# Copies of turned rows split between two engines, expert loads waited for one by one, and three bias additions in one

## The edit

In wavelet attention ScalarE keeps the copies of q, and VectorE gets those of k; of the four second turnings of q in a round ScalarE copies the heads with an even number and VectorE the odd ones. Turning the rows of the next head is moved from the sixth to the second maximum of a head. TensorE waits for each head's q copy at that head's first exponential, instead of for all four at the first. In the experts' phase each expert's weights have a semaphore of their own, w2 is loaded expert by expert, the gates are spread in two halves of four experts, and the reload of the input tokens and the next phase's small loads are issued after the second spread. In diagonal attention q, k and v lie in one tile of three buffers, and their biases are added in one operation. Many semaphores now share a name with those of other phases; this adds no instruction.

```diff
-                            items.append(... [("rows", b, h + 1)] if i == 5 and h % 4 < 3 else []) + [("max", b, h, i)])
+                            items.append(... [("rows", b, h + 1)] if i == 1 and h % 4 < 3 else []) + [("max", b, h, i)])
...
-                        elif kind in ("rows", "norm"):
-                            T.wait_ge(*(rows_done if kind == "rows" else o_done)(*u, 1))
+                        elif kind == "rows":
+                            T.wait_ge(*rows_q(*u))
+                            T.wait_ge(*rows_k(*u))
+                        elif kind == "norm":
+                            T.wait_ge(*o_done(*u, 1))
...
-                            T.wait_ge(*{"qrow": q_done, "max": maxed, "exp": exped, "yt": y_added}[kind](*u))
+                            T.wait_ge(*{"qrow": q_done[u[-1] % 2], "max": maxed, "exp": exped, "yt": y_added}[kind](*u))
...
                 def pe_max(b, h, i):
                     if i == 0:
-                        T.wait_ge(*rows_done(b, h, 1))
+                        T.wait_ge(*rows_q(b, h))
+                        T.wait_ge(*rows_k(b, h))
...
-                    if kt == 0 and hh == 0:
-                        T.wait_ge(*q_done(b, 4 * g + 3))
+                    if kt == 0:
+                        T.wait_ge(*q_done[hh % 2](b, 4 * g + hh))
...
+                def dve_rows(b, h):
+                    V.wait_ge(*rows_turned(b, h, 1))
+                    V.tensor_copy(kT[:, h % 8, :], psum[0:ROWS, slot("rows", b, h) + 1, :].bitcast(BF16)).then_inc(*rows_k.up(b, h))
+
+                def dve_qrow(b, h):
+                    V.wait_ge(*q_turned(b, h))
+                    V.tensor_copy(qT[:, h % 8, :], psum[0:ROWS, slot("qrow", b, h), :].bitcast(BF16)).then_inc(*q_done[1].up(b, h))
...
                 def act_rows(b, h):
-                    for n, dst in enumerate((qT, kT)):
-                        A.wait_ge(*rows_turned(b, h, n))
-                        A.copy(dst[:, h % 8, :], psum[0:ROWS, slot("rows", b, h) + n, :].bitcast(BF16)).then_inc(*rows_done.up(b, h, n))
+                    A.wait_ge(*rows_turned(b, h, 0))
+                    A.copy(qT[:, h % 8, :], psum[0:ROWS, slot("rows", b, h), :].bitcast(BF16)).then_inc(*rows_q.up(b, h))
...
-                    SP.dma_start(res[:, :, :], xt).then_inc(*again.one())
-                    fr.sp_first()
...
                     for e in range(E_):
-                        SP.dma_start(w1[:, e, :], a["moe_w1"][e]).then_inc(*ldw.one())
-                    SP.dma_start(w2[:, :, :], a["moe_w2"].rearrange("e (f p) d -> p (e f) d", p=P)).then_inc(*ldw.one())
+                        SP.dma_start(w1[:, e, :], a["moe_w1"][e]).then_inc(*ldw[e].one())
+                        SP.dma_start(w2[:, e * FT:(e + 1) * FT, :], a["moe_w2"][e].rearrange("(f p) d -> p f d", p=P)).then_inc(*ldw[e].one())
...
-                        SP.dma_start(gall[:, k % 2], wide(spill[b:b + 1, :, g * BANK:(g + 1) * BANK], 0, P)).then_inc(*spread[k % 2].one())
+                        for half in range(2):
+                            es = slice(half * E_ // 2, (half + 1) * E_ // 2)
+                            SP.dma_start(gall[:, k % 2, es], wide(spill[b:b + 1, es, g * BANK:(g + 1) * BANK], 0, P)).then_inc(*spread[k % 2][half].one())
+                        if k == 1:
+                            SP.dma_start(res[:, :, :], xt).then_inc(*again.one())
+                            fr.sp_first()
...
-                    T.wait_ge(*ldw.all())
...
+                        if n < E_:
+                            T.wait_ge(*ldw[e].all())
...
-                        if e == 0:
-                            G.wait_ge(spread[k % 2].sem, 16 * (k // 2 + 1))
+                        if e % (E_ // 2) == 0:
+                            G.wait_ge(spread[k % 2][e // (E_ // 2)].sem, 16 * (k // 2 + 1))
...
-                    V.tensor_tensor(qf[:, s, :], bank(bk)[:, 0:2 * HID], bias[:, 0:2, :].rearrange("p n h -> p (n h)"), ALU.add)
-                    V.tensor_tensor(vf[:, t % 3, :], bank(bk)[:, 2 * HID:3 * HID], bias[:, 2, :], ALU.add).then_inc(*biased.up(t))
+                    V.tensor_tensor(qkv[:, t % 3, :], bank(bk)[:, 0:3 * HID], bias[:, :, :].rearrange("p n h -> p (n h)"), ALU.add).then_inc(*biased.up(t))
```

More of the change, by code:

```diff
@@ L370, in phase_M @@
                 x_turned = signal("m_x_turned", ks)
-                xT_done = signal("m_xT_done", ks)
+                xT_done = signal("rows_by_act", ks)
                 bc_made = signal("m_bc_made", ks)
                 bc_done = signal("m_bc_done", ks)
-                paired = signal("m_pairs_made", ks)
+                paired = signal("pieces_made", ks)
                 gm_done = signal("m_pairs_masked", ks)
@@ L378, in phase_M @@
                 decays = signal("m_decay_done", [(i, j) for i in ks for j in range(4)])
-                val_done = signal("m_val_done", [(i, j) for i in ks for j in range(3)])
+                val_done = signal("weighed", [(i, j) for i in ks for j in range(3)])
                 skip_done = signal("m_skip_done", ks)
@@ L385, in phase_M @@
                 yT_done = signal("m_yT_done", ks)
-                projected = signal("m_projected", range(NT))
-                out_done = signal("m_out_done", range(NT))
+                projected = signal("projected", range(NT))
+                out_done = signal("out_done", range(NT))
                 convs = {i: [i + SLOTS] for i in range(3, SK - SLOTS)}
@@ L394, in phase_M @@
                 t_normed = signal("tc_normed", gs)
-                t_turned = signal("tc_turned", [(g, b) for g in gs for b in bs])
+                t_turned = signal("y_turned", [(g, b) for g in gs for b in bs])
                 t_chan = signal("tc_channels_done", [(g, b) for g in gs for b in bs])
-                t_made = signal("tc_made", [(g, b) for g in gs for b in bs])
-                tanhed = signal("tc_tanh_done", [(g, b) for g in gs for b in bs])
+                t_made = signal("made", [(g, b) for g in gs for b in bs])
+                tanhed = signal("activated", [(g, b) for g in gs for b in bs])
                 faded_in = signal("tc_mixed", gs)
@@ L1128, in maxes @@
                         for i in range(CT):
-                            items.append(([("rows", b, h)] if h == 4 * g and i == 0 else [("rows", b, h + 1)] if i == 5 and h % 4 < 3 else []) + [("max", b, h, i)])
+                            items.append(([("rows", b, h)] if h == 4 * g and i == 0 else [("rows", b, h + 1)] if i == 1 and h % 4 < 3 else []) + [("max", b, h, i)])
                     return items
@@ L1183, in phase_C @@
                 rows_turned = signal("rows_turned", pair("rows", 2))
-                rows_done = signal("wl_rows_done", pair("rows", 2))
+                rows_q = signal("rows_by_act", at("rows"))
+                rows_k = signal("rows_by_dve", at("rows"))
                 q_turned = signal("wl_q_turned", at("qrow"))
-                q_done = signal("wl_q_done", at("qrow"))
+                q_done = [signal("wl_q_done_" + e, [u for u in at("qrow") if u[1] % 2 == n]) for n, e in enumerate(("act", "dve"))]
                 first_pass = signal("scored", at("max"))
@@ L1196, in phase_C @@
                 o_done = signal("wl_o_done", pair("norm", 2))
-                wo_made = signal("wl_out_made", [(b, j) for b in bs for j in range(2)])
+                wo_made = signal("made", [(b, j) for b in bs for j in range(2)])
                 wo_read = signal("wl_out_read", [(b, j) for b in bs for j in range(2)])
-                conved = signal("wl_conv_done", bs)
-                y_turned = signal("wl_y_turned", [(b, g) for b in bs for g in range(4)])
+                conved = signal("out_done", bs)
+                y_turned = signal("y_turned", [(b, g) for b in bs for g in range(4)])
                 y_added = signal("out_added", [(b, j) for b in bs for j in range(2)])
@@ L1497, in dve @@
                             dve_max(*u)
+                        elif kind == "rows":
+                            dve_rows(*u)
+                        elif kind == "qrow" and u[1] % 2:
+                            dve_qrow(*u)
                         elif kind == "shift":
@@ L1529, in act_rows @@
                 def act_rows(b, h):
-                    for n, dst in enumerate((qT, kT)):
-                        A.wait_ge(*rows_turned(b, h, n))
-                        A.copy(dst[:, h % 8, :], psum[0:ROWS, slot("rows", b, h) + n, :].bitcast(BF16)).then_inc(*rows_done.up(b, h, n))
+                    A.wait_ge(*rows_turned(b, h, 0))
+                    A.copy(qT[:, h % 8, :], psum[0:ROWS, slot("rows", b, h), :].bitcast(BF16)).then_inc(*rows_q.up(b, h))
                 def act_qrow(b, h):
                     A.wait_ge(*q_turned(b, h))
-                    A.copy(qT[:, h % 8, :], psum[0:ROWS, slot("qrow", b, h), :].bitcast(BF16)).then_inc(*q_done.up(b, h))
+                    A.copy(qT[:, h % 8, :], psum[0:ROWS, slot("qrow", b, h), :].bitcast(BF16)).then_inc(*q_done[0].up(b, h))
```

(31 more changed lines are left out.)

## What the kernel has to compute

```python
# wavelet attention, 16 heads of 8, on half the length (L = 1024)
a = (xe + xo) * inv ; det = (xe - xo) * inv
q, k, v = (a @ wq), (a @ wk), (a @ wv)          # reshaped to heads
att = softmax(einsum('bqhd,bkhd->bhqk', q, k) / sqrt(hd))
o = einsum('bhqk,bkhd->bqhd', att, v) @ wo
y = stack([(o + det) * inv, (o - det) * inv]) ; return same_dwconv(y, conv_w)

# experts: top 2 of 8
gates = (one_hot(topi) * softmax(topv)[..., None]).sum(axis=1)
for e in range(8):
    y = y + gates[:, e:e + 1] * (gelu(xt @ w1[e] + b1[e]) @ w2[e] + b2[e])

# diagonal attention, 16 heads of 8
Q, K, V = X @ W_q + b_q, X @ W_k + b_k, X @ W_v + b_v
A = softmax(scores) ; out = diagonal(A)[..., None] * V ; return out @ W_o + b_o
```

## Where the time went without the edit

| | before |
|---|---|
| median of 3 | 4543.96 us (4539.2 to 4545.47) |
| the profiled execution | 4546.03 us, span 4544.7 us |
| busy TensorE, VectorE, ScalarE, GpSimd | 3632.6, 3337.0, 2946.2, 920.6 us |
| phase C, about 550 to 1212 us: one opening stretch with maxima alone (600 to 640 us), then eight rounds | |
| phase D, about 1212 to 1745 us | gates' spread to all partitions: 8 loads of 2048 KB, median 14.1 us to landing |
| phase F, about 2500 to 3740 us | VectorE 9 tenths or more in every slice |

### One profiled run, no edit

One profiled execution on the slowest core, in us unless ns is written; L12 is line 12 of the kernel. 1 busy time (PEld: TensorE's weight loads), 2 busy tenths in 40 slices (PEclk: granted clock), 3 DMA queues, 4 the chain that ended last, 5 costly groups with the idle time before them and its releaser, 6 DMA issues.

```text
span 4544.7 us, 75045 instructions
## 1 busy us (share of the span) xinstructions
PE 3632.6 (80%) x29334; PEld 1892.4 (42%) x29334; DVE 3337.0 (73%) x5219; ACT 2946.2 (65%) x4912; POOL 920.6 (20%) x1314
## 2 busy tenths in 40 slices
PE   6999779889599999899998455555555557899998
PEld 4666523233244445566666111111111114566676
DVE  6778676576430115778887899999999996778887
ACT  3655346656343444566665799999998996566665
POOL 2444401000066661000000322222232120000000
PEclk8999868889799999899999555555555558899999
DMA  1000000000221110000000101111110010000000
GB/s 46 1 1 1 3 0 1 1 1 1 58 57 39 37 23 20 6 11 7 7 2 7 26 18 21 21 21 21 21 21 19 17 26 19 6 11 4 9 2 20
DMA packets 152127, 72.37 MB, mean 16 GB/s; under 512 B 122179, under 2 KB 136142, under 8 KB 151758
## 3 DMA queue, kind: packets, MB, share of 16 engines
q1 hardware_dynamic: 151774, 67.56, 7.0%
HBM read 31.75 MB, written 2.23 MB: 7 GB/s over the span
## 4 chain that ended last, share of the span: by engine, by line
PE 43%; DVE 26%; issue 14%; ACT 6%; DMA 1%; POOL 0%; SPq 0%; DVEq 0%; ACTq 0%; POOLq 0%
DVE d_negmax L2716 12%; PE psum L2245 6%; PE psum L2274 6%; DVE f_m_E L2344 6%; PE psum L2260 5%; PE psum L1906 5%; PE psum L1929 5%; PE psum L1302 3%; PE psum L1291 2%; PE psum L1270 2%; DVE f_pT_E L2363 2%; ACT d_junk L2774 2%; DVE wl_negmax L1408 1%; ACT wl_p L1543 1%; PE psum L2648 1%
## 5 line engine op out<-in xcount | busy, mean ns | idle before, releaser
L2716 DVE TENSOR_REDUCE d_negmax<-psum 128x1 f32<-128x1024 f32 x1024 | 1175.8, 1211 | 52.3 <-PE psum L2648 51.1
L2774 ACT ACTIVATE d_junk<-psum,d_negmax 128x1024 bf16<-128x1024 f32 x1024 | 1137.9, 1113 | 105.7 <-DVE d_negmax L2716 97.9
L2648 PE MATMUL psum<-d_qT,d_kT 64*128 64x512 bf16 x2048 | 605.8, 601 | 551.1 <-ACT d_junk L2774 530.2
L2438 ACT ACTIVATE hidden<-psum,f_nm_E 128x1024 f32<-128x1024 f32 x512 | 566.0, 1112 | 144.2 <-DVE f_nm_E L2347 144.1
L2344 DVE TENSOR_REDUCE f_m_E<-psum 128x1 f32<-128x1024 f32 x512 | 601.9, 1217 | 47.4 <-PE psum L2245 46.1
L2648 PEld LDWEIGHTS psum<-d_qT,d_kT 64*128 64x128 bf16 x2048 | 105.7, 101 | 1052.6 <-ACT d_junk L2774 992.1
L2245 PE MATMUL psum<-f_k_E,f_q_swapped_E 64*128 64x512 f32 x1024 | 527.1, 625 | 6.5 <-ACT hidden L2438 6.5
L2245 PE MATMUL psum<-f_k_E,f_q_E 64*128 64x512 f32 x1024 | 526.8, 624 | 3.5 <-DMA f_q_swapped_E<-f_q_E 2.6
L2445 ACT COPY f_pT_E<-psum 128x512 f32<-128x512 f32 x512 | 299.4, 585 | 322.5 <-PE psum L2260 322.5
L2274 PE MATMUL psum<-f_pT_E,f_v_E 128*64 128x128 f32 x8192 | 504.9, 276 | 2.5 <-DVE residual L2374 2.5
L2363 DVE COPY f_pT_E<-psum 128x512 f32<-128x512 f32 x512 | 351.4, 686 | 159.2 <-PE psum L2260 149.8
(11 more groups left out here) (337 smaller groups left out, 4754.1 us busy)
## 6 DMA issues: line engine op xcount, KB each, us to landing
moe_gates_on_all<-moe_gate_spill SPq DMA_DIRECT2D x8, 2048.0 KB, 14.1
f_q_swapped_E<-f_q_E SPq DMA_DIRECT2D x64, 128.0 KB, 2.3
moe_w<-in_moe_w SPq DMA_DIRECT2D x8, 256.0 KB, 4.1
out<-residual SPq DMA_DIRECT2D x1, 2048.0 KB, 8.7
residual<-in_hidden_states SPq DMA_DIRECT2D x2, 768.0 KB, 8.2
residual<-in_hidden_states SPq DMA_DIRECT2D x2, 256.0 KB, 3.1
m_taps<-in_m_conv SPq DMA_DIRECT2D x4, 128.0 KB
level_sums<-in_c_sums SPq DMA_DIRECT2D x1, 512.0 KB
```

Of the source, the lines that this page charges most:

```text
L2438: A.activation(pb[:, u % 2, f * 2 * BANK:(f + 1) * 2 * BANK], two(2 * f), ACT.Exp, bias=nm[:, u % 4:u % 4 + 1], scale=SC, accum_out=rs[:, ...
L2648: last = T.matmul(bank(2 + 2 * (at % 3) + jj), kT[half, s, jb * P:(jb + 1) * P], qT[half, s, hf * BANK:(hf + 1) * BANK], start=True, stop= ...
L2716: V.tensor_reduce(mh[:, t % 2, n // 2, n % 2:n % 2 + 1], two(2 + 2 * (at % 3)), X, ALU.max, negate=True).then_inc(*maxed.up(at))
L2774: A.activation(junk[:, at % 3, :], two(2 + 2 * (at % 3)), ACT.Exp, bias=mh[:, t % 2, n // 2, n % 2:n % 2 + 1], accum_out=sh[:, t % 2, n // ...
```

## Timing with the edit

The edit saved 1.2% of the run time.

The changed kernel took 4491.81 us (median of 4 runs, 4491.42 to 4491.97) against 4544.72 us before: ratio 0.9881, 95% interval 0.9864 to 0.9898.

The account below looks back on a forecast made before the run. VectorE was taken to bound the opening round and diagonal attention, with TensorE waiting on copies and gates elsewhere. Wavelet attention -19 us, experts' start -6 and diagonal attention -4.6 summed to -30 us: 4514 us, range 4494 to 4534.

Parts of the forecast that it names:

- the clock: Wavelet attention, just after a round change: noted as low there, given no term in the sum.
- VectorE's copy, and with it the round change: Wavelet attention: VectorE copies of about 1.2 us; 1.5 us saved at each of eight round changes, 12 us.
- the moved copies: Wavelet attention: 48 copies moved add 58 us to VectorE, which elsewhere has gaps.
- Within the rounds: Wavelet attention: k copy ends about 0.8 us sooner; three heads in seven rounds give back 0.5 us each, 10 us.
- The opening: Wavelet attention, first batch's opening round, bound by VectorE: three added copies of 1.2 us less 0.8 us, +3 us.
- The experts' start: Start of the experts: half the gates land in about half the 14 us, cutting TensorE's 8.31 us wait; 6 us saved.
- the weights' split: Experts' phase: splitting the weights gives nothing, since weights were not waited for.
- Diagonal attention: VectorE-bound: one addition costs about 0.55 us instead of 0.70, 0.145 us in each of 32 tiles, -4.6 us.
- The rival: Wavelet attention: VectorE's copies delay reductions, 21 heads lose 1.2 us each, round changes gain nothing; 4561 us; chance of slower 0.05.

## Review

### Why the prediction was wrong

The direction and the place were right, the size was not: 30 us forecast, 53 measured. The kernel before with the new wavelet attention alone was 51.5 us faster, so nearly everything lies there, where 19 us were forecast.

**The main cause of the measured outcome** is that at a round change of wavelet attention (the step from one four heads to the next) TensorE no longer waits behind six copies on one engine, and that this pays twice. Once as wait: from the output copy to the first scores of the next round it was 6.15 us and is 3.96. And once as clock: before, each of the seven round changes was followed by 6.8 to 13.7 us at the low level (1.2 of 2.4 GHz), 75 us in all, while TensorE had hardly a gap; after, one of 3.4 us is left. Time at the low level in all eight rounds fell from 122.8 to 44.4 us. The full change with only the round change's copies returned to ScalarE took 4524.1 us on a chip where the kernel before took 4550.0: about half the gain was gone. The short round change is not the whole of it: with the next head's rows turned late again it was as short, 3.96 us, and in the profiled execution the clock was low behind five of the seven.

**The step that failed: the clock was seen and not counted.** The prediction said that the clock is low just after a round change and left it out of the sum. That filling the gap can keep it up was shown by the kernel before with eleven matmuls, whose results nobody reads, put into each gap and all copies as they were: in its profiled execution the low clock fell from 122.8 to 51.1 us, the rounds from 548.8 to 531.7 us. At this 0.24 us for each us of low clock the 78.4 us that the change removed are worth 19 us. The profiled execution was the fastest of eleven; by the medians this kernel gained 9 us (ratio 0.9981, interval 0.9972 to 0.9990), as the clock stays up in some executions only, and one with eight matmuls 14 us. So 9 to 19 us is what these runs support. TensorE's busy time for the same work fell by more, 30.5 us in the change and 29 us in the kernel with filled gaps (482.2 us before; 470.7 less 7 times 2.54 for the filling), but there only 17 us of it shortened the rounds: the rest became waits for the other engines. The Trainium skill, "TensorE: Matmul & The Clock Gate", section "HAM oscillation — how this bites in real kernels", describes waits, there for DMA, that drop the clock for the work behind them again and again. The trace shows the same pattern, with 0.50 granted in the 13.5 us behind a round change before and 1.00 after, and behind waits for copies of at most 2.56 us.

**A term mis-sized: VectorE's copy, and with it the round change.** The copy was taken as 1.2 us, from a float32 read of 1024 elements of PSUM at 1.21. The copies are bf16, 75 x 1024, and took 0.69 us (ScalarE: 1.0). So the moved copies put 33 us on VectorE and not 58, and a round change gave more than the 1.5 us forecast. The changed kernel with the round change's copies returned to ScalarE and the gap filled with eleven matmuls has rounds of 520.7 us with 54.5 us at the low clock; the changed kernel has 498.6 with 44.4. With 0.24 us for each us of low clock taken off, that is about 20 us for all of them, where 12 were forecast; in the five rounds that open with a round change and have no low clock in either kernel it is 2.2 to 2.4 us each. The Trainium skill, "VectorE: DVE Perf Modes", section "Why PSUM operands drop a tier", says that a PSUM operand still allows the mode for 16-bit data that takes two at a time, while float32 stays at one; the trace agrees with 0.69 us against 1.22 us for the float32 copy of 1024 elements.

**Within the rounds** 10 us were forecast: 0.5 us for each of three heads in seven rounds, as the k copy ends sooner. The kernel before with eleven filling matmuls and the changed kernel with the round change's copies returned and the same filling differ in these copies and in the place of the turning alone; their rounds took 531.7 and 520.7 us at nearly the same low clock, so 11 to 12 us. The mechanism held: before, TensorE waited 0.70 to 0.77 us for the k copy at ten heads within the rounds, after at none. That the total fits is in part luck, as the gain is not even: 2.6 to 2.8 us in each of four rounds without low clock (what the earlier turning gives is in it), not 1.5, and less in the others.

These three parts, 19 us for the clock, 20 for the round changes and 11 to 12 within the rounds, come from one chain of kernels, each with one step more than the last (before; its gaps filled; two engines and the earlier turning within the rounds; two engines at the round changes too), whose rounds took 548.8, 531.7, 520.7 and 498.6 us. The steps have to add up to the 50 us; what the runs show is how it splits.

**The opening** was to cost 3 us and cost 0.4: the copies took 0.67 to 0.69 us and not 1.2, and two of the three later heads' copies took the place of a wait of 0.61 us that VectorE had there for TensorE's first scores.

**The experts' start** was to give 6 us and gave 3.7, from the gates' turning to the first down product. The mechanism was right (the wait for gated hiddens fell from 8.31 to 4.31 us), but half of the gates took 10.2 us to be usable, not half of the 14.4 that the whole took; why is not shown. Nothing pointed to the weights' split, as forecast.

**Diagonal attention** was to give 4.6 us and gave 1.9. The sum of two durations is not what two additions cost: they overlap by about 0.08 us, so one operation in place of two saved 0.07 us in a tile and not 0.145; times 32 that is 2.2 us.

**The rival**, that copies on VectorE hold the reductions back, did not come: VectorE's idle time before the reductions went from 161.5 to 72.2 us, and it had that room.

**Open.** How much of the gain is the clock is known only within 9 to 19 us, as the clock's drops vary between executions of one kernel. The changed kernel with the round change's copies on ScalarE took 0.9931 of the time before, and 0.9926 with its gaps filled, on another chip: there the timed runs do not tell the filling from nothing, and only the traces speak for it. What the earlier turning of the rows is worth is not settled: with it put back alone the kernel took 4505.7 us, ratio 0.9906 against 0.9881, and the intervals overlap.

### What to carry to other kernels

A wait of TensorE that is followed by work at a low clock can cost more than its length: look behind the gap at the granted clock and the durations of equal matmuls, and price those stretches in the sum, as a separate term with its own doubt. Take a copy's time from an operation of the same type of data and the same memory, not from one of the same number of elements. And take what back-to-back operations on one engine cost from start to start, not from their durations.

### What the runs showed of the hardware

- Time at the low clock was worth 0.24 to 0.31 us for each us removed (17.1 of 71.7 us; 8.1 of 34.2; 3.9 of 13.7 us between two kernels with the same code in that phase; 20.0 of 64.8 between eight and eleven filling matmuls). At the low clock two matmuls of 512 columns take 1.06 us and at the full one 0.60; with the gaps filled the same work kept TensorE busy 29 us less and the rounds were 17 us shorter, so the rest of it turned into waits.
- The clock varies between executions of one kernel: the kernel with filled gaps took 4525.7 to 4544.6 us, and that with the round change's copies returned 4506.6 to 4530.0, while the full change stayed within 0.6 us. In the first two the clock granted over the whole execution goes with the time: 0.823 in the fastest and 0.817 in the slowest of the one, 0.822 and 0.818 of the other.
- The clock can fall behind short waits: in the kernel with the rows turned late the longest wait of TensorE at and just ahead of the round change was 1.11 us in four cases in which the clock fell behind it.
- VectorE copies 75 x 1024 bf16 from PSUM in 0.69 us and 128 x 1024 float32 in 1.22 us; ScalarE takes 1.0 us for the first.
